# Graph attention on one core: the 32 matmuls of a pair in another order over the eight PSUM banks

## The chip, the cores and the metric

The kernel runs on one core of a Trainium2 chip. The metric is the device time in microseconds; lower is better. Nothing but this kernel runs on the chip.

## What is computed

One graph attention layer over 6144 nodes with 512 features, 8 heads of 64 outputs, and a dense 6144 x 6144 adjacency matrix of 0 and 1, with a residual:

```python
h = jnp.maximum(_layernorm(x, axis=-1), 0.0)
h = jnp.einsum('ni,hif->hnf', h, W)
s1 = jnp.einsum('hnf,hf->hn', h, a1)
s2 = jnp.einsum('hnf,hf->hn', h, a2)
scores = leaky_relu(s1[:, :, None] + s2[:, None, :], 0.2)
scores = jnp.where(adj[None] > 0, scores, NEG_BIG)
att = jax.nn.softmax(scores, axis=-1)
out = jnp.einsum('hnm,hmf->hnf', att, h)     # then heads side by side
return x + elu(out)
```

exp(leaky_relu(s1 + s2)) is one product of a row factor and a column factor where s1 + s2 is positive and another such product where it is not. So the kernel needs no score matrix: for each head it splits the adjacency matrix by the sign of s1 + s2 into two matrices of the classes b and c and multiplies each with scaled node features.

## The kernel before

Three stages prepare the data (normalised features times W, the scores s1 and s2, the adjacency mask of the first block, and the scaled features "parts" in DRAM). They take the first 388 us and are not touched. The rest is the main stage, and the change is in it.

The main stage has NS = 48 **steps**: 6 blocks of 1024 output nodes (BT = 8 tiles of 128), and 8 heads for each block. A step goes through NU = 24 **pairs** k of 2 x 128 neighbour nodes (e = 0 and 1). For one pair

- ScalarE (L805), and for seven of the 24 pairs VectorE for one of the two halves (L838), compare s1 with -s2;
- VectorE makes from the comparison and the adjacency bits the fp8 matrix b8 (L852) and then c8 (L858), each 1024 x 2 wide, in one of RING = 4 slots, and increments b_ready and c_ready;
- TensorE (L997) issues 32 matmuls: for each of the 8 output tiles t, each half e and each class, it loads a 128 x 128 piece of b8 or c8 as weights and streams one of the pair's four rows of parts (128 x 130, f16). Tile t accumulates in PSUM bank t, class b in its columns 0 to 129, class c in columns 130 to 259. The last matmul of the pair increments pair_done, which frees the ring's slot and, at the end of a step, tells VectorE that all banks are complete.

Each bank is accumulated over all 24 pairs of a step, and there are eight banks in all, so the next step needs the very banks that the last one filled. VectorE takes them out in take_sums (L875): four instructions, each multiplying two banks by their factors into SBUF. Instruction j waits for banks 2j and 2j+1 by banks_done (for j = 3 by pair_done) and increments sums_ready. The first pair of a step (opens) waits on sums_ready before it writes bank 0, 2, 4 and 6. In VectorE's own program order take_sums of a step stands behind the making of pairs 0 and 1 of the next step (SUMS_AT = 1), so that TensorE has two pairs in hand. The rest of the epilogue (L882 to L929) is spread over the pairs of the next step.

The first 39 steps also build the mask of a later block (six instructions L182 each, "masked" steps below); the last nine do not. SyncE's queue brings the rows of parts in chunks of four pairs (CH = 4, two slots, waiting on pair_done and announced by parts_ready), s1, and the adjacency rows; GpSimd's queue stores the outputs and loads x once in a block. Every order is the program's own; there is no planner.

Of the kernel before, what the change touches and what calls it, by code (L numbers as in the profile page):

```python
# [6 lines left out]
def gat_kernel(nc, x, adj, w, a1, a2, out):  # L7
# [15 lines left out]
    BT = 8  # L23
# [26 lines left out]
    with ExitStack() as ctx:  # L50
# [3 lines left out]
        def sem(name):  # L54
            return ctx.enter_context(nc.semaphore(name))

        def carve(region, at, shape, dtype, size):

            n = size
            for s in shape:  # L60
                n *= s
            piece = region[:, at:at + n].bitcast(dtype)
            if len(shape) > 1:
                names = "abcdef"[:len(shape)]
                piece = piece.rearrange(f"p ({' '.join(names)}) -> p {' '.join(names)}",
                                        **dict(zip(names, shape)))
            return piece, at + n
# [15 lines left out]
        b8, _ = carve(arena, ring_at, (RING, BN, 2), f8, 1)  # L83
        b32, ring_at = carve(arena, ring_at, (RING, BN // 2), i32, 4)
        c8, _ = carve(arena, ring_at, (RING, BN, 2), f8, 1)
# [75 lines left out]
        def own(engine, kind):  # L161

            engine.sem_inc(passed[kind], 1)
# [551 lines left out]
        banks_done = sem("banks_done")  # L715
        sums_ready = sem("sums_ready")
# [262 lines left out]
        @block.tensor  # L979
        def _(pe):  # L980
            nc.tensor.sem_inc(pair_done, PD0)

            def pair(s, g, k, opens):
                now = UG * (G * s + g) + k
                if k % CH == 0:
                    pe.wait_ge(parts_ready[k // CH], 16 * (G * s + g + 1))
                pe.wait_ge(b_ready, now + 1)
                pe.wait_ge(c_ready, RING + now + 1)
                own(nc.tensor, "pe")
                for t in range(BT):  # L990
                    if opens and t % 2 == 0:

                        pe.wait_ge(sums_ready, BT // 2 * s + t // 2 + 1)
                        own(nc.tensor, "pe")
                    for e in range(2):
                        for which, of in enumerate((b8, c8)):
                            last = nc.tensor.matmul(  # L997
                                bank[t][:, which * HALF:(which + 1) * HALF], of[:, k % RING, t * P:(t + 1) * P, e],
                                parts[:, k // CH, k % CH, e, which, :], start=opens and e == 0 and which == 0,
                                stop=False, skip_group_check=True)  # L1000
                    if t < BT - 1 and t % 2 == 1:
                        last.then_inc(banks_done, 1)
                last.then_inc(pair_done, 1)

            with pe.Fori(0, NS) as s:
                for k in range(UG):
                    pair(s, 0, k, k == 0)
                with pe.Fori(1, G) as g:
                    for k in range(UG):
                        pair(s, g, k, False)  # L1010
# [47 lines left out]
```

## Time and profile before

| | us |
|---|---|
| median of 3 runs | 2624.98 (2623.3 to 2626.73) |
| profiled execution, its own time | 2624.56 |
| its span, first to last instruction | 2623.0 |
| TensorE matmul busy | 2393.6 (91%) |
| VectorE busy | 2425.0 (92%) |
| ScalarE busy | 2280.2 (87%) |
| mean granted TensorE clock | 0.966 |

The span is that of the profiled execution, whose own time is 1.6 us more. Engines overlap, so the busy times are no terms of the time. A matmul counts as busy from its start until its results have landed; in a stream they overlap, and a stream of 220 ns matmuls can start one every 58 ns.

### The profile page before, as it was taken

How to read it: one execution, taken by the hardware profiler on the slowest of the kernel's cores; microseconds unless marked ns; L12 is line 12 of the kernel's file. 1: busy time of each engine (PE TensorE's matmuls, PEld its weight loads, DVE VectorE, ACT ScalarE, POOL GpSimd, SP SyncE). 2: the span in 40 equal slices, each digit the busy share in tenths (PEclk: the TensorE clock that was granted, in tenths of full speed). 3: DMA queues.
4: the chain of work that ended last, by engine and by line, in shares of the span. 5: the costliest groups of instructions: out<-in, count | busy, mean ns of one | idle time of the engine just before them, and what ended most of it. 6: DMA issues, size and time to landing. Idle time of an engine off the chain costs nothing.

```text
span 2623.0 us, 101394 instructions
## 1 busy us (share of the span) xinstructions
PE 2393.6 (91%) x37842; PEld 2327.1 (89%) x37842; DVE 2425.0 (92%) x3881; ACT 2280.2 (87%) x2320; POOL 90.4 (3%) x106
## 2 busy tenths in 40 slices
PE   6995009999999999999999999999999999999996
PEld 5874009999999999999999999999999999999996
DVE  5665979999999999999999999999999999999997
ACT  3443449999999999999999999999999999999995
POOL 1321000000000000000000000000000000000000
PEclk9997559999999999999999999999999999999998
DMA  6764676565656656566565575656576554423222
GB/s 188 214 208 139 211 244 177 157 170 172 170 164 218 166 163 176 158 208 190 157 169 172 170 221 157 175 159 177 157 235 163 157 169 125 150 77 89 78 77 73
DMA packets 389703, 432.65 MB, mean 165 GB/s; under 512 B 164784, under 2 KB 337200, under 8 KB 389680
## 3 DMA queue, kind: packets, MB, share of 16 engines
q1 hardware_dynamic: 382768, 407.23, 54.0%
q0 software_dynamic: 6912, 25.17, 2.6%
q8 instruction: 8, 0.13, 0.0%
q14 instruction: 15, 0.12, 0.0%
HBM read 356.25 MB, written 38.34 MB: 150 GB/s over the span
## 4 chain that ended last, share of the span: by engine, by line
PE 45%; DVE 25%; issue 11%; DVEq 5%; ACT 2%; DMA 2%; POOL 0%; ACTq 0%; SPq 0%; POOLq 0%
PE banks L997 45%; DVE arena L858 6%; DVE arena L852 6%; DVE arena L838 3%; ACT arena L805 2%; DVEq L852 2%; DVE arena L882 1%; DMA arena<-parts_dram 1%; DVE mask L182 1%; DVE scratch L641 1%; DVEq L875 1%; DVE scratch L888 1%; DVE scratch L913 1%; DVE scratch L651 1%; DVE scratch L647 1%
## 5 line engine op out<-in xcount | busy, mean ns | idle before, releaser
L997 PE MATMUL banks<-arena 128*128 128x130 f16 x36864 | 2188.5, 220 | 171.9 <-DVE arena L858 159.8
L997 PEld LDWEIGHTS banks<-arena 128*128 128x128 fp8e5 x36864 | 2157.8, 97 | 204.0 <-issue 186.1
L805 ACT ACTIVATE arena<-arena,neg_s 128x1024 int8 (+1 forms) x1968 | 2076.1, 1139 | 93.6 <-DVE arena L858 77.3
L852 DVE SCALAR_TENSOR_TENSOR arena<-arena,pattern 128x512 int32<-128x512 int32 x1152 | 860.3, 747 | 33.6 <-ACT arena L805 18.9
L858 DVE SCALAR_TENSOR_TENSOR arena<-arena 128x512 int32<-128x512 int32 x1152 | 789.9, 686 | 0.0
L838 DVE TENSOR_SCALAR arena<-arena,neg_s 128x1024 uint8 (+1 forms) x336 | 252.2, 751 | 0.0
L182 DVE TENSOR_SCALAR mask<-adj_bytes 128x1024 uint8<-128x1024 int32 x285 | 209.8, 741 | 28.2 <-DMA adj_bytes<-in_adj 18.6
L466 PE MATMUL banks<-scratch 128*128 128x264 f32 x768 | 175.0, 386 | 1.7 <-DVE scratch L326 1.7
L466 PEld LDWEIGHTS banks<-scratch 128*128 128x128 f32 x768 | 144.2, 190 | 25.7 <-issue 2.5
L875 DVE TENSOR_TENSOR arena<-banks,coef 128x520 f32<-128x520 f32 x192 | 120.7, 692 | 21.8 <-PE banks L997 21.8
L408 ACT COPY arena<-banks 128x512 f32 (+1 forms) x48 | 27.9, 582 | 76.3 <-PE banks L466 76.3
L1023 POOL DMA_DIRECT2D out<-scratch x24 | 14.7, 619 | 2166.8 <-DVE scratch L929 2166.7
L682 ACT CAST scratch<-scratch 128x1040 f16<-128x1040 f32 x32 | 34.6, 1081 | 43.1 <-DVE scratch L639 41.9
L305 POOL TENSOR_TENSOR scratch<-scratch,arena 128x512 f32<-128x512 f32 x48 | 60.3, 1256 | 157.2 <-ACT arena L408 157.2
L882 DVE TENSOR_TENSOR arena<-arena 128x1040 f32<-128x1040 f32 x48 | 59.4, 1237 | 0.1
L351 DVE COPY scratch<-banks 128x512 f32<-128x512 f32 x24 | 16.6, 691 | 42.4 <-PE banks L450 42.4
L396 ACT ACTIVATE scratch<-scratch,small 128x512 f32<-128x512 f32 x48 | 36.5, 806 | 22.2 <-DVE small L343 22.2
L450 PE MATMUL banks<-ident,scratch 128*128 128x128 f32 x192 | 28.3, 285 | 27.2 <-ACT scratch L396 26.8
L450 PEld LDWEIGHTS banks<-ident,scratch 128*128 128x128 f32 x192 | 22.1, 144 | 34.6 <-issue 18.2
L813 ACT ACTIVATE scratch<-scratch,zero_col 128x512 f32<-128x512 f32 x48 | 34.0, 707 | 13.5 <-DVE scratch L905 13.5
L682 ACT CAST adj_bytes<-scratch 128x1040 f16<-128x1040 f32 x16 | 17.3, 1081 | 22.7 <-DVE scratch L639 22.2
L639 DVE TENSOR_TENSOR scratch<-arena,fm 128x1040 f32 (+1 forms) x24 | 29.8, 1242 | 7.3 <-DVE scratch L651 4.3
(76 smaller groups left out, 472.2 us busy)
## 6 DMA issues: line engine op xcount, KB each, us to landing
arena<-parts_dram SPq DMA_DIRECT2D x288, 520.0 KB, 3.9
adj_bytes<-in_adj SPq DMA_DIRECT2D x285, 512.0 KB, 4.5
arena<-s1t_dram SPq DMA_DIRECT2D x48, 512.0 KB, 4.1
parts_dram<-scratch SPq DMA_DIRECT2D x16, 1040.0 KB, 5.0
scratch<-in_x SPq DMA_DIRECT2D x24, 512.0 KB, 5.9
scratch<-in_x POOLq DMA_DIRECT2D x24, 512.0 KB, 8.2
out<-scratch POOLq DMA_DIRECT2D x24, 512.0 KB, 5.6
parts_dram<-adj_bytes SPq DMA_DIRECT2D x8, 1040.0 KB, 4.9
```

What stands on the lines that cost most here:

```text
L182: return nc.vector.tensor_scalar(mask[:, bass.ts(chunk, AC)], rows, 0.0, float(TOP), ALU.is_gt, ALU.mult)
L305: nc.gpsimd.tensor_tensor(colsum, colsum, hx[:, bass.ds(2 * n + e, 1), :, 0:F].rearrange("p t h f -> p (t h) f"), ALU.add).then_inc(colsum ...
L450: last = nc.tensor.transpose(bank[e][:, c * P:(c + 1) * P], xin[:, k % 2, e, c * P:(c + 1) * P], ident[:])
L466: last = nc.tensor.matmul(bank[2 + 2 * e + half][:, 0:WIDE], hn_t[:, k % 2, c, e, :], w_sb[:, c, half, :], start=(c == 0), stop=(c == KC - 1))
L682: nc.scalar.copy(part(k, which, 0), of).then_inc(high_ready[which], 1)
L805: nc.scalar.activation(cmps[:, k % RING, :, e], s1b[:, bass.ds(s & 1, 1), :].rearrange("p a n -> p (a n)"), ACT.Sign, bias=neg_s2[:, 2 * k ...
L838: nc.vector.tensor_scalar(cmp8[:, k % RING, :, 1], s1b[:, bass.ds(s & 1, 1), :].rearrange("p a n -> p (a n)"), neg_s2[:, 2 * k + 1, bass.d ...
L852: nc.vector.scalar_tensor_tensor(out=b32[:, slot, :], in0=cmp32[:, slot, :], scalar=pattern32[:, bass.ds(k * H + (s & (H - 1)), 1)], in1=a ...
L858: nc.vector.scalar_tensor_tensor(out=c32[:, slot, :], in0=cmp32[:, slot, :], scalar=-1, in1=adjacency, op0=ALU.bitwise_xor, op1=ALU.bitwis ...
L875: nc.vector.tensor_tensor(sums[:, 2 * j:2 * j + 2], banks[:, 2 * j:2 * j + 2, 0:2 * HALF].rearrange("p t (x f) -> p t x f", x=2), factors, ...
L882: nc.vector.tensor_tensor(sums[:, :, 0, :], sums[:, :, 0, :], sums[:, :, 1, :], ALU.add).then_inc(classes_added, 1)
L997: last = nc.tensor.matmul(bank[t][:, which * HALF:(which + 1) * HALF], of[:, k % RING, t * P:(t + 1) * P, e], parts[:, k // CH, k % CH, e, ...
```

## The change

In pair() of TensorE's program the three loops over tile t, half e and class are turned around: the tile was the outermost, and is now the innermost. Each bank used to get its four matmuls of a pair in succession; now each of the four rows of parts goes through all eight banks in turn. The wait on sums_ready stays ahead of the first matmul on banks 0, 2, 4 and 6 of the opening pair, and the increments of banks_done stay on the last matmul of banks 1, 3 and 5, so both move with their matmuls. The number of matmuls, weight loads, waits and increments is unchanged, and no other engine's program is touched.

```diff
-                for t in range(BT):
-                    if opens and t % 2 == 0:
-
-                        pe.wait_ge(sums_ready, BT // 2 * s + t // 2 + 1)
-                        own(nc.tensor, "pe")
-                    for e in range(2):
-                        for which, of in enumerate((b8, c8)):
+                for e in range(2):
+                    for which, of in enumerate((b8, c8)):
+                        for t in range(BT):
+                            if opens and e == 0 and which == 0 and t % 2 == 0:
+
+                                pe.wait_ge(sums_ready, BT // 2 * s + t // 2 + 1)
+                                own(nc.tensor, "pe")
                             last = nc.tensor.matmul(
                                 bank[t][:, which * HALF:(which + 1) * HALF], of[:, k % RING, t * P:(t + 1) * P, e],
                                 parts[:, k // CH, k % CH, e, which, :], start=opens and e == 0 and which == 0,
                                 stop=False, skip_group_check=True)
-                    if t < BT - 1 and t % 2 == 1:
-                        last.then_inc(banks_done, 1)
+                            if e == 1 and which == 1 and t < BT - 1 and t % 2 == 1:
+                                last.then_inc(banks_done, 1)
                 last.then_inc(pair_done, 1)
```

## Rows read from the trace of the kernel before

**Rows 1.** The page: span, busy time and share, instructions.

```profile
span 2623.0 us, 101394 instructions
PE 2393.6 (91%) x37842; PEld 2327.1 (89%) x37842; DVE 2425.0 (92%) x3881; ACT 2280.2 (87%) x2320; POOL 90.4 (3%) x106
```

**Rows 2.** Two whole masked steps and two without masks, from take_sums to take_sums.

```profile
core 0: us, PE busy (x) PEld busy (x) DVE busy (x) ACT busy (x) POOL busy (x), PEclk, DMA share, GB/s
1221.71:1267.81 46.10, 45.63 (x773) 44.96 (x771) 45.71 (x74) 43.35 (x43) 0.00 (x0) 1.00 0.62 159
1267.81:1313.92 46.11, 45.58 (x772) 44.91 (x770) 45.72 (x76) 44.43 (x44) 0.00 (x0) 1.00 0.59 168
2237.90:2283.39 45.49, 45.42 (x772) 44.89 (x770) 42.47 (x69) 44.02 (x44) 4.63 (x8) 1.00 0.44 128
2283.39:2328.87 45.48, 45.41 (x772) 44.88 (x770) 42.44 (x69) 44.20 (x44) 0.00 (x0) 1.00 0.40 128
```

**Rows 3.** Waits in the main stage: engine and line, awaited; total us, times, longest.

```profile
PE banks L997 <- DVE arena L858: 13.8, 34, 0.6
...
PE banks L997 <- DMA arena<-parts_dram: 6.9, 4, 1.9
```

**Rows 4.** Matmuls alone in 16 us of two steps without a wait.

```profile
1225.20:1241.20 16.00, 16.00 (x278) 16.00 (x276) 1.00 0.80 166
1243.00:1259.00 16.00, 16.00 (x278) 16.00 (x276) 1.00 0.57 166
```

**Rows 5.** The matmuls of the second stretch: duration in ns, min/median/max.

```profile
L997 PE MATMUL banks<-arena x278: 217/220/223, 1242.8 to 1259.0; 128*128 128x130 f16 x139
```

**Rows 6.** Timeline of VectorE from one step to the next: start, us, idle before.

```profile
1221.71 2.52 DVE L875 TENSOR_TENSOR arena<-banks,coef 128x520 f32<-128x520 f32 x4 [0.99 <-PE banks L997]
1224.15 0.74 DVE L852 SCALAR_TENSOR_TENSOR arena<-arena,pattern 128x512 int32<-128x512 int32 x1
1224.81 0.75 DVE L838 TENSOR_SCALAR arena<-arena,neg_s 128x1024 uint8 x1
1225.47 0.68 DVE L858 SCALAR_TENSOR_TENSOR arena<-arena 128x512 int32<-128x512 int32 x1
```

**Rows 7.** Timeline of the weight loads there.

```profile
1220.41 1.91 PEld L997 LDWEIGHTS banks<-arena 128*128 128x128 fp8e5 x32
1222.53 3.52 PEld L997 LDWEIGHTS banks<-arena 128*128 128x128 fp8e5 x53 [0.21 <-issue]
```

**Rows 8.** The chain of waits ahead of take_sums (DVEq: VectorE's sequencer).

```profile
1218.99 2.12 PE banks L997 x36
1221.11 0.03 issue
...
1221.37 0.21 DVEq L875
...
1221.67 0.04 issue
1221.71 0.07 DVE arena L875
```

**Rows 9.** All take_sums instructions; the last four, at the kernel's end.

```profile
L875 DVE TENSOR_TENSOR arena<-banks,coef x192: 682/691/707, 433.5 to 2603.1; 128x520 f32<-128x520 f32 x192
...
2601.32 2.52 DVE L875 TENSOR_TENSOR arena<-banks,coef 128x520 f32<-128x520 f32 x4 [4.53 <-PE banks L997]
```

**Rows 10.** TensorE's wait in the middle of a masked step.

```profile
1242.22 7.98 PE L997 MATMUL banks<-arena 128*128 128x130 f16 x134 [0.40 <-DVE arena L858]
```

**Rows 11.** Its four waits for rows of parts, one in each of four blocks.

```profile
813.46 2.78 PE L997 MATMUL banks<-arena 128*128 128x130 f16 x29 [1.90 <-DMA arena<-parts_dram]
...
1184.97 3.20 PE L997 MATMUL banks<-arena 128*128 128x130 f16 x52 [1.54 <-DMA arena<-parts_dram]
...
1555.17 2.03 PE L997 MATMUL banks<-arena 128*128 128x130 f16 x32 [1.84 <-DMA arena<-parts_dram]
...
1925.13 4.07 PE L997 MATMUL banks<-arena 128*128 128x130 f16 x67 [1.57 <-DMA arena<-parts_dram]
```

**Rows 12.** Around the first of them: PE busy, weight loads busy, granted clock.

```profile
811.00:812.00 1.00, 0.56 (x10) 0.38 (x7) 1.00 1.08 368
812.00:813.00 1.00, 0.00 (x0) 0.00 (x0) 1.00 1.00 388
813.00:814.00 1.00, 0.54 (x10) 0.57 (x11) 1.00 1.55 236
...
815.00:816.00 1.00, 1.00 (x12) 1.00 (x10) 0.50 1.28 291
...
818.00:819.00 1.00, 1.00 (x21) 1.00 (x19) 1.00 1.04 367
...
814.10:817.50 3.40, 3.40 (x35) 3.40 (x33) 0.50 1.02 203
...
818.00:2600.00 1782.00, 1762.40 (x29735) 1737.99 (x29733) 1.00 0.54 155
```

## The prediction

> **What bounds the kernel now.** I read the busy times first. TensorE, VectorE and ScalarE are all at 87 to 92% [rows 1], so shares do not decide; the period of a step does. I therefore cut the main stage from one take_sums to the next. A step without masks lasts 45.49 us and TensorE's matmuls are busy for 45.42 of them, while VectorE has 3 us to spare: TensorE is the bound. A masked step lasts 46.1 us with VectorE busy for 45.7: there both are tight [rows 2].
>
> Next, the pace of an undisturbed stream: 278 matmuls touch a stretch of 16 us, and as each lasts 0.22 us they started within 16.22 us, one every 58.35 ns [rows 4, 5]. A pair of 32 is 1.867 us, 24 pairs are 44.8 us. So 0.7 us of an unmasked step of 45.49 us is not stream, and as no wait inside it is listed for TensorE, it sits at the joint between two steps.
>
> The joint is the place of the change. The chain of waits shows the matmul that completes bank 1, the eighth of the last pair, ending at 1221.11; VectorE's sequencer then needs until 1221.71 before the first take_sums instruction starts [rows 8]. The four instructions of 0.69 us take 2.52 us together, so they follow at 0.61 us each [rows 6]. The first ends at 1222.40, and weights for the next step's bank 0 are loaded from 1222.53, 0.13 us later [rows 7]. Eight matmuls take 0.47 us, less than 0.61, so in the opening pair TensorE follows VectorE two banks at a time. But when the last instruction frees banks 6 and 7, only eight matmuls of that pair are left. The eviction of 2.5 us lies under 24 matmuls of the old step and 24 of the new one, which is why the joint costs just 0.7 us.
>
> **What the change does to the joint.** *At its front*: bank 1 is now complete with matmul 26 of the last pair and not with the eighth. 18 matmuls x 58.35 ns = 1.05 us. The start of take_sums moves by that, relative to the matmul stream; the 0.60 us of sequencer behind the wait stays. The other three increments come 0.12 us apart, faster than VectorE's 0.61, so they cost nothing more. *At its back*: the first eight matmuls of the opening pair now visit all eight banks, so the seventh waits for the fourth take_sums instruction. After it 26 matmuls of the pair are left, not eight: again 18 x 58.35 ns = 1.05 us. Together 2.10 us for each joint. Nothing on TensorE can be done meanwhile: the stream is in order, and the opening pair's other 24 matmuls stand behind the blocked one.
>
> The new period by TensorE is 45.49 + 2.10 = 47.59 us. That is more than VectorE's 45.7 us of work in a masked step and ScalarE's 44 [rows 2], so every step becomes TensorE's, masked or not.
>
> **What is given back.** In most masked steps TensorE stands before pair 10 until VectorE has made c8: 0.40 us idle [rows 10], 34 waits in all, 13.8 us [rows 3]; in start-to-start terms 0.16 us more each (220 ns duration less 58 ns pace), so 0.56. VectorE resumes its pairs behind take_sums 1.05 us later than before, TensorE 2.10 us later, so VectorE gains 1.05 us of lead, more than the 0.56 it lacked: these waits go. Likewise the four waits for rows of parts. That load is triggered by the end of the last pair, which does not move, and is needed before pair 4, which comes 2.10 us later; the waits cost 1.54 to 1.90 + 0.16, at most 2.06 [rows 11]. They just vanish. Both are already in the statement that every period becomes 47.59. The ring of four slots takes nothing back: with two pairs made ahead, VectorE needs the slots of the opening pair only four pairs on, and is later there by half of what TensorE is.
>
> **The sum without the clock.** The first take_sums starts at 433.5, the last group at 2601.32 [rows 9]: 47 periods in 2167.8 us, 46.12 on average. After: 47 x 47.59 = 2236.7, so +68.9. The first and the last group also move by 1.05 us against the matmuls ahead of them, once: +70.0. (By parts: 47 x 2.10 = 98.7, less 34 x 0.56 = 19.0, less 7.5 for the parts, less 1.6 for the dip that followed one of these, gives 70.6 + 1.05; the two agree within 2 us.)
>
> **The clock.** The price of a dip is in this trace. After the longest of these waits the granted clock fell to 0.50 for 3.4 us, 0.6 us after the matmuls had resumed [rows 12]. At the half clock, 1.2 GHz, 35 matmuls of 0.315 us touch those 3.4 us, about 31 to 32 starts, which take 1.8 us at 2.4 GHz: a dip costs 1.6 us. The three other waits, 1.54 to 1.84 us, brought none: from 818 to 2600 us the clock is at 1.00 throughout [rows 12]. The new joint is as thin as those: from the end of the old step's stream VectorE takes 1.05 us longer to free bank 0, TensorE then issues two matmuls every 0.61 us, and only after 3.1 us does it stream again, eight matmuls in that time. One in four by the four waits would be 12 dips; about a third of each would fall on time that TensorE waits anyway. I take 12 x 1.0 = +12 us, with 0 and 47 x 1.6 = 75 as the ends.
>
> The Trainium skill (TensorE: Matmul & The Clock Gate, "A second HAM failure mode: psum-queue depth-cycling") says that a kernel cycling through PSUM banks can leave TensorE small idle times between groups of matmuls, often enough for its clock to swing between half and full. This trace agrees as far as one dip after four waits goes; by that rule the joints would add towards 75 us, without it nothing.
>
> **The pace of a matmul.** The trace has no matmul stream in the new order. In the present one, three of four matmuls go to the bank of the one before; then none does. Durations in the clean stretch run from 217 to 223 ns around 220 [rows 5], so at most 3 ns hang on the kind of a matmul: -3 or +3 ns x 36864 = -110 or +110 us as bounds. The weights, rows and banks visited are the same, each as often, so I take 0. The skill's same page ("Back-to-back issue gap") gives N / 2.4 + 2.5 ns for an isolated matmul at full clock, 56.7 ns here against 58.35 in the row; if the new order reached that, an estimate would be -61 us.
>
> **Forecast.** 2624.6 (the profiled execution's own time; the median is 0.4 higher) + 70 + 12 = 2706.6, with the median 2707 us.
>
> **Rivals.**
> *No dips*: everything as above, 2695. For it: three of four similar waits brought none.
> *A dip at most joints*: 2695 + 40 to 75 = 2735 to 2770. For it: with eight matmuls in 3.1 us the joint is emptier than the stretch of one wait of 1.5 us between full streams.
> *The pace falls because every matmul changes bank*: +1 to 3 ns, +37 to 110 us on top, 2745 to 2815. Against it: nothing in the rows says that a change of bank costs.
> *The pace rises* (the other side): if repeated accumulation into one bank is what keeps the pace above its best, a saving of more than 82 us / 36864 = 2.2 ns of the 3 ns bound makes the kernel faster; at 3 ns 2597.
> *The joint is not longer* (the change does nothing): if the waits on sums_ready had ended long before TensorE came, it would be free. Against it: loading resumes 0.13 us behind the first instruction's end.
>
> **How the numbers follow.** Chances: forecast with few dips, none included, 0.66; many dips 0.18; slower pace 0.07; a pace faster by 0.5 to 2 ns 0.04, which leaves it slower than before; joint not longer 0.02; faster by pace 0.03. A measurement of this kernel tells about 0.2%, 5 us, from no change: faster 0.03, same 0.02, slower 0.95. The range, 2682 to 2762, runs from a slightly faster pace without dips to dips at nine joints in ten; what is left out is about 2 in 10.
>
> **What would show it.** In the trace after: take_sums to take_sums 47.6 us in masked and unmasked steps alike (plus 1.6 where a dip falls); VectorE idle about 1 us more ahead of L875; take_sums in 2.5 us as before; the waits of TensorE on L858 at pair 10 and on parts_dram gone; 278 matmuls per 16 us; dips of the clock only at joints. Wrong would be: a period near 46 (nothing lost), a count other than 278 (the pace), or the clock at 0.50 outside the joints.

## The result, and the profile after

The changed kernel takes 2700.66 us (median of 4 runs, 2698.46 to 2703.11), the kernel before 2624.51 us in the same comparison. The ratio is 1.0289 (95% interval 1.0272 to 1.0307): 76 us slower. The forecast was 2707 us, in a range of 2682 to 2762.

The total is close, but two terms behind it were wrong, in opposite directions. The rows show both.

First the page, against [rows 1]; then the windows from take_sums to take_sums, a masked step and two without masks, against [rows 2].

```profile
span 2696.9 us, 101394 instructions
...
PE 2396.6 (89%) x37842; PEld 2330.3 (86%) x37842; DVE 2431.1 (90%) x3881; ACT 2279.9 (85%) x2320; POOL 90.6 (3%) x106
```

```profile
1337.66:1385.45 47.79, 45.70 (x768) 45.08 (x768) 45.81 (x75) 44.43 (x44) 0.00 (x0) 0.96 0.60 161
2484.49:2532.30 47.81, 45.69 (x768) 45.10 (x768) 42.82 (x68) 44.17 (x44) 0.00 (x0) 0.96 0.27 78
2342.32:2388.74 46.42, 44.29 (x768) 43.71 (x768) 42.49 (x69) 41.45 (x42) 0.00 (x0) 1.00 0.31 97
```

The work is the same and the engines' busy times hardly moved; the steps are longer. Masked steps and steps without masks now take the same 47.8 us, as forecast, but for another reason than forecast: their granted clock is 0.96 on average. The third row is a step in which no dip of the clock fell: 46.42 us, where the forecast had 47.59.

The timeline of TensorE at a joint, and the chain of waits ahead of take_sums, against [rows 7, 8]:

```profile
1383.30 1.87 PE L997 MATMUL banks<-arena 128*128 128x130 f16 x30
1386.30 0.27 PE L997 MATMUL banks<-arena 128*128 128x130 f16 x2 [1.13 <-DVE arena L875]
1386.90 0.27 PE L997 MATMUL banks<-arena 128*128 128x130 f16 x2 [0.33 <-DVE arena L875]
1387.51 0.30 PE L997 MATMUL banks<-arena 128*128 128x130 f16 x2 [0.33 <-DVE arena L875]
1388.11 3.12 PE L997 MATMUL banks<-arena 128*128 128x130 f16 x28 [0.30 <-DVE arena L875]
```

```profile
1383.75 1.10 PE banks L997 x19
1384.84 0.03 issue
...
1385.11 0.21 DVEq L875
...
1385.40 0.04 issue
1385.45 0.07 DVE arena L875
```

The joint is what the prediction described: TensorE stands idle for 1.13 us, then issues two matmuls for each take_sums instruction, 0.61 us apart, and streams again only when the fourth is done. The sequencer's 0.6 us between the completed bank and L875 is unchanged (1384.84 to 1385.45), and the four instructions take 2.52 us as before:

```profile
1385.45 2.52 DVE L875 TENSOR_TENSOR arena<-banks,coef 128x520 f32<-128x520 f32 x4 [1.59 <-PE banks L997]
```

The waits on L858 and on parts [rows 3] give way to the waits on take_sums, 180 of them between 440 and 2600 us. VectorE in turn waits ahead of take_sums 44 times there, 74.7 us in all, where it had waited 12 times, 16.2 us:

```profile
PE banks L997 <- DVE arena L875: 93.6, 180, 1.1
DVE arena L875 <- PE banks L997: 74.7, 44, 2.4
...
PE banks L997 <- DMA arena<-parts_dram: 1.1, 1, 1.1
```

What was not foreseen is in the two next views: windows of matmuls around this joint (as [rows 12]), and two windows of 16 us of undisturbed stream (as [rows 4]).

```profile
1385.00:1386.00 1.00, 0.17 (x3) 0.00 (x0) 1.00 0.95 320
1386.00:1387.00 1.00, 0.37 (x4) 0.26 (x4) 1.00 0.92 279
1387.00:1388.00 1.00, 0.48 (x4) 0.13 (x2) 0.81 0.99 348
1388.00:1389.00 1.00, 0.89 (x9) 0.92 (x10) 0.50 1.14 307
...
1390.00:1391.00 1.00, 1.00 (x13) 1.00 (x11) 0.50 1.46 207
...
1392.00:1393.00 1.00, 1.00 (x21) 1.00 (x19) 1.00 1.27 290
```

```profile
1393.00:1409.00 16.00, 16.00 (x285) 16.00 (x283) 1.00 0.47 131
2495.00:2511.00 16.00, 16.00 (x286) 16.00 (x283) 1.00 0.24 67
```

The clock falls to 0.50, that is from 2.4 to 1.2 GHz, while the opening pair is still short of work, and stays there for 3.4 us, in which the rest of the opening pair runs. The clock's records hold 45 such dips for 47 joints, all of them at joints. And the pace is faster: 285 or 286 matmuls touch 16 us, where it was 278, and a count other than 278 was one of the prediction's own signs of being wrong. 16.22 us / 285.5 = 56.8 ns instead of 58.35.

### The profile page after: what moved, and what is told of

It reads as the page before. It is cut to its first block, busy times and chain, and to the rows that moved or that the text cites. A ratio compares the mean times of both kernels' runs of the same rounds, so it can differ in the third digit from the quotient of the medians.

```text
span 2696.9 us, 101394 instructions
## 1 busy us (share of the span) xinstructions
PE 2396.6 (89%) x37842; PEld 2330.3 (86%) x37842; DVE 2431.1 (90%) x3881; ACT 2279.9 (85%) x2320; POOL 90.6 (3%) x106
## 4 chain that ended last, share of the span: by engine, by line
PE 75%; DVE 6%; issue 4%; DVEq 2%; ACT 1%; DMA 1%; ACTq 0%; POOL 0%; SPq 0%; POOLq 0%
PE banks L997 75%; DVE arena L875 2%; ACT arena L805 1%; DVEq L875 1%; DVE scratch L641 1%; DMA arena<-mask 1%; DVE scratch L651 1%; DVE scratch L647 1%; DVE adj_bytes L651 0%; DVE adj_bytes L647 0%; DVEq L852 0%; DMA arena<-parts_dram 0%; DMA arena<-s1t_dram 0%; DVE arena L858 0%; DVE arena L852 0%
## 5 line engine op out<-in xcount | busy, mean ns | idle before, releaser
L858 DVE SCALAR_TENSOR_TENSOR arena<-arena 128x512 int32<-128x512 int32 x1152 | 790.2, 686 | 0.0
L875 DVE TENSOR_TENSOR arena<-banks,coef 128x520 f32<-128x520 f32 x192 | 120.9, 692 | 84.7 <-PE banks L997 84.5
```

What stands on the lines that cost most here:

```text
L858: nc.vector.scalar_tensor_tensor(out=c32[:, slot, :], in0=cmp32[:, slot, :], scalar=-1, in1=adjacency, op0=ALU.bitwise_xor, op1=ALU.bitwis ...
L875: nc.vector.tensor_tensor(sums[:, 2 * j:2 * j + 2], banks[:, 2 * j:2 * j + 2, 0:2 * HALF].rearrange("p t (x f) -> p t x f", x=2), factors, ...
```

## The experiments

All times were taken beside runs of the kernel before on the same chip. "Period" is from take_sums to take_sums. "Dips" counts the falls of the granted clock to 0.50 between the first and the last take_sums.

**The joint alone, and its two halves.** Four kernels choose the order by pair. `opens` is the first pair of a step, `closes` the last; by_tile is the old order, by_row the new one. Where `closes` is used, TensorE's inner loop is written out, 24 pairs in its code for 16. The lines that go with it (the lists of the orders, and which matmul is a bank's first and last) are left out here.

```diff
-                for e in range(2):
-                    for which, of in enumerate((b8, c8)):
-                        for t in range(BT):
+                for t, e, which in (by_tile if opens else by_row):             # opening pair old
+                for t, e, which in (by_tile if closes else by_row):            # last pair old
+                for t, e, which in (by_tile if opens or closes else by_row):   # joint old
+                for t, e, which in (by_row if opens or closes else by_tile):   # joint new
```

Opening pair old:

> Only the opening pair of a step goes tile by tile again; all other pairs, the last one of a step included, go row by row. Theory (the joint costs 1.05 us at its front and 1.05 us at its back, and the dips of the clock come from the thin back): the back part goes, the dips go with it, and with the faster pace of 56.8 ns a step without masks takes 45.4 us, a masked one about 46.2 because VectorE bounds it; in all 2620 to 2640 us. Rival (the dips and the loss come from the order inside all pairs, not from the joint): about 2695 to 2700 us, with dips still in nearly every step.

Last pair old:

> Only the last pair of a step goes tile by tile again; the opening pair and all others go row by row. Theory: the front part of 1.05 us goes, take_sums starts under 24 matmuls as before, but the opening pair still waits for the fourth take_sums instruction: a step without masks takes 45.4 us when no dip falls in it. The thin stretch shrinks from 3.1 us to about 2, so dips become rare: 2620 to 2645 us. Rival (dips come with any opening that visits all banks first): dips in most steps and 2670 to 2690 us.

Joint old, middle new:

> The last and the opening pair of each step go tile by tile, the 22 others row by row. Theory: the joint costs nothing more than before, and only the faster pace of the 22 pairs (56.8 for 58.35 ns, 1.1 us a step) is left: steps without masks 44.4 us for 45.49, masked steps held by VectorE near 46.0; no dips but those of waits for parts; 2605 to 2620 us, faster than the kernel before. Rival (the pace gain is itself an effect of the idle joints, TensorE having rested): the pace is back at 58.35 ns and the time at 2625.

Joint new, middle old:

> The reverse of the last: only the last and the opening pair go row by row, the 22 others tile by tile at the old pace. Theory: joint loss of 2.10 us as in the changed kernel, period without a dip 47.5 us, against 46.4 with the fast pace. Dips fall in fewer steps, since each step is longer, and the time is 2695 to 2710. If all joints dipped as in the changed kernel, 47 x 1.1 us more than it: about 2750. Rival (no joint loss, the row order as such is slow): near 2630.

| kernel | us | ratio (95% interval) | period masked / without masks | dips |
|---|---|---|---|---|
| before | 2625.38 | 1 | 46.1 / 45.49 | 1 |
| changed | 2700.66 | 1.0289 (1.0272 to 1.0307) | 47.79 / 47.8 | 45 |
| opening pair old | 2634.87 | 1.0040 (1.0028 to 1.0052) | 46.47 / 45.64 | 1 (of 6.8 us) |
| last pair old | 2624.43 | 0.9998 (0.9988 to 1.0008) | 46.12 or 47.0 / 45.41 | 13 |
| joint old | 2610.26 | 0.9949 (0.9932 to 0.9965) | 46.11 / 44.63 | 1 |
| joint new | 2704.21 | 1.0305 (1.0285 to 1.0326) | 47.51 or 48.8 / 47.51 or 49 | 12 |

Two steps without a dip, one masked and one not, in windows of the kernel with only the joint new:

```profile
1340.03:1387.54 47.51, 45.39 (x768) 44.80 (x768) 45.81 (x75) 44.42 (x44) 0.00 (x0) 1.00 0.59 159
...
2490.20:2537.71 47.51, 45.38 (x768) 44.80 (x768) 42.63 (x69) 44.20 (x44) 0.00 (x0) 1.00 0.27 78
```

This kernel is the forecast's own case: old pace, new joint. Its period without a dip is 47.51 us, where the forecast had 47.59, the same in masked steps and in those without; it has 12 dips, where 12 were guessed (from four waits, so that the exact count is chance); and it takes 2704 us, where 2707 were forecast. Two pairs of 24 in the new order cost as much as the whole change. With both in the old order and all 22 others in the new, the kernel is 0.5% faster than before.

Each half costs its share. In steps without masks, over the 44.63 us of the kernel with the old joint, the late front costs 1.0 us (45.64) and the late back 0.8 (45.41), and both 1.8 (46.4, the changed kernel without a dip). That is somewhat under 2 x 18 x 56.8 ns = 2.04. The likely reason is that in the kernel with the old joint ScalarE has become tight (44.09 us busy of 44.63), so that its period is not TensorE's alone: between 2200 and 2580 us its VectorE waits 17 times for ScalarE, 9.6 us in all, and in the kernel before, in the same stretch of time, 7 times, 3.5 us:

```profile
1353.43:1399.53 46.10, 44.77 (x770) 43.87 (x768) 45.71 (x75) 44.42 (x44) 0.00 (x0) 1.00 0.59 167
2408.65:2453.28 44.63, 44.51 (x772) 43.82 (x770) 42.37 (x68) 44.09 (x44) 0.00 (x0) 1.00 0.28 83
...
DVE arena L852 <- ACT arena L805: 9.6, 17, 0.7
```

The rivals in the expectations fall: the faster pace doesn't depend on idle joints (it stays with the old joint), and dips come with the new joint, not with the new order in the middle. How many come is another matter. The joint of the kernel with only the joint new is idle exactly as the changed kernel's, yet only 12 of its 47 joints dip. Here is one that did not, and the granted clock over it:

```profile
1388.39 0.27 PE L1003 MATMUL banks<-arena 128*128 128x130 f16 x2 [1.12 <-DVE arena L875]
1388.99 0.27 PE L1003 MATMUL banks<-arena 128*128 128x130 f16 x2 [0.33 <-DVE arena L875]
...
1387.54:1392.00 4.46, 2.62 (x38) 2.21 (x39) 4.46 (x8) 3.00 (x3) 0.00 (x0) 1.00 0.97 264
```

With the last pair old the dips did not vanish, as all but one did with the opening pair old: 13 remained, each in an otherwise 46.1 us masked step that then took 0.9 longer.

**Idleness as the cause of the dips.** If it is, work added to the joint must make the kernel faster. The changed kernel gets 20 matmuls behind the last pair and 6 behind each of the first three pairs of banks of the opening pair, into PSUM columns that nothing reads.

```diff
+            def idle(t, k):
+                return nc.tensor.matmul(bank[t][:, 2 * HALF:2 * HALF + HALF], b8[:, k % RING, 0:P, 0],
+                                        parts[:, k // CH, k % CH, 0, 0, :], start=False, stop=False, ...)
...
+                    if opens and len(seen) in (2, 4, 6) and t % 2 == 1 and which == 0 and e == 0:
+                        for _ in range(6):
+                            idle(0, k)
...
+                if closes:
+                    for _ in range(20):
+                        last = idle(BT - 1, k)
                 last.then_inc(pair_done, 1)
```

First try:

> The changed kernel with work added: 20 more matmuls behind the last pair of a step (into unused columns of bank 7) and six more behind each of the first three pairs of banks of the opening pair (into unused columns of bank 0), 38 a step, all of which lie where TensorE waits for take_sums. The output is the same. Theory (the dips come from TensorE standing nearly idle at the joint, and cost 1.1 to 1.4 us a step): no dips, masked steps near 46.7 and steps without masks at 46.4 to 46.5 us, 2645 to 2660 us, so the kernel gets some 45 us faster by doing more. Rival (the loss is the wait for take_sums alone and the clock only follows): 2700 us or more, by up to 38 x 0.057 x 47 = 102.

It took 2962 us, ratio 1.1272 (1.1241 to 1.1303), which neither theory had. The timeline of TensorE at a joint, and the line of the instruction queue:

```profile
1293.31 1.30 PE L990 MATMUL banks<-arena 128*128 128x130 f16 x20
1302.74 0.38 PE L1008 MATMUL banks<-arena 128*128 128x130 f16 x2 [8.14 <-issue]
```

```profile
q8 instruction: 434, 7.11, 1.1%
```

The wait of 8.14 us has no engine behind it ("issue"), and TensorE's instructions came in 434 packets, 7.11 MB, where the kernel with the old joint, which has the same written-out loop but not the 38 matmuls, has 10 packets. So this run tells of the length of the loop's code and nothing of the dips. The next three have 16 pairs in the code, as many as the kernel before (the expectation below says 17, a miscount), by another nesting of the loops:

```diff
-                for k in range(UG):                 # 24 pairs written out
-                    pair(s, 0, k, k == 0)
-                for g in range(1, G):
-                    for k in range(UG):
-                        pair(s, g, k, False, g == G - 1 and k == UG - 1)
+                pair(s, 0, 0, True)
+                with pe.Fori(0, G - 1) as g:
+                    for k in range(1, UG):
+                        pair(s, g, k, False)
+                    pair(s, g + 1, 0, False)
+                for k in range(1, UG):
+                    pair(s, G - 1, k, False, k == UG - 1)
```

Both fillings:

> The same 38 extra matmuls a step as in the kernel filled before, but with TensorE's loop written so that 17 pairs instead of 24 stand in its code: that kernel's TensorE waited up to 8 us for its own instructions, with 434 packets on the instruction queue for 10. Theory (the dips come from TensorE standing nearly idle at the joint): no dips, few instruction packets, steps of 46.4 to 46.7 us, 2645 to 2660 us. Rival (the loss is the wait alone): the extra matmuls gain nothing, 2700 us or more.

Only behind the last pair:

> Only the 20 extra matmuls behind the last pair, in the wait for the first take_sums instruction; the opening pair issues two matmuls in 0.61 us as in the changed kernel. Theory: the stretch of near idleness falls from 3.1 to about 2 us, few or no dips: 2645 to 2665 us. If the thin opening pair alone suffices for a dip: near 2700 us.

Only in the opening pair:

> Only the 3 x 6 extra matmuls in the opening pair; the wait of 1.3 us behind the last pair stays empty. Theory: as one idle wait of 1.3 us is shorter than the waits of 1.5 to 1.8 us for parts that brought no dip in the kernel before: no dips, 2645 to 2655 us. If waits of that size suffice: near 2700 us.

| changed kernel with | us | ratio to before (95% interval) | period masked / without | dips |
|---|---|---|---|---|
| 38 extra matmuls a step | 2640.89 | 1.0062 (1.0045 to 1.0079) | 46.47 / 46.42 | 0 |
| the 20 at the front | 2641.67 | 1.0062 (1.0045 to 1.0078) | 46.47 / 46.42 | 0 |
| the 18 at the back | 2643.17 | 1.0066 (1.0050 to 1.0083) | 46.47 / 46.42 | 0 |

Windows of a masked step and one without masks, both fillings:

```profile
1315.27:1361.74 46.47, 46.47 (x810) 45.89 (x807) 45.80 (x74) 44.43 (x44) 0.00 (x0) 1.00 0.59 166
2431.34:2477.76 46.42, 46.42 (x809) 45.86 (x807) 42.48 (x68) 44.20 (x44) 0.00 (x0) 1.00 0.27 80
```

1824 more matmuls make the kernel 60 us faster than the changed one. So the dips cost about 60 us, and either filling alone suffices against them. The wait itself stays, and the faster pace pays for most of it, so that 16 us are left.

These three kernels differ from the changed one in the nesting of the loops too, and no run has that nesting without a filling. What speaks against the nesting as the cause is that it leaves the joint alone: each kernel with one filling keeps the other half of the joint as it was. The first line is the wait ahead of the opening pair with only its back filled, the second the wait for the second take_sums instruction with only the front filled:

```profile
1366.81 0.27 PE L1008 MATMUL banks<-arena 128*128 128x130 f16 x2 [1.12 <-DVE arena L875]
...
1365.11 0.27 PE L1008 MATMUL banks<-arena 128*128 128x130 f16 x2 [0.33 <-DVE arena L875]
```

And the kernel with the opening pair old, whose loops are nested as before, keeps the same wait of 1.13 us at the front and has a single dip, 10.8 us behind a joint; the one of the kernel before stands 11.4 us behind a joint. The front matters as well: with the last pair old the opening pair is thin and TensorE still waits 0.7 us ahead of it in masked steps, and there are 13 dips; with the front filled it is as thin, that wait is gone, and there are none (these two differ in the nesting too).

**The pace.** Which change from matmul to matmul costs 1.5 ns? In the old order the bank is repeated in three of four matmuls, and the row of parts is another each time.

Two banks at a time:

> All pairs go two tiles at a time: for each two banks that take_sums frees together, the four rows of parts in turn, each through both banks. Joint as before the change (bank 1 complete after eight matmuls, eight matmuls behind the last wait). Bank changes with every matmul, row of parts with every second. Theory 'bank' (the pace of 56.8 ns comes from no matmul following one in its own bank): pace 56.8 in all 24 pairs, steps without masks 44.4 us, 2605 to 2612 us. Theory 'row' (a change of the row, of the weight source or of the column half costs 2 to 4 ns): half of the changes are left, pace 57.5, steps without masks 44.9 us, 2610 to 2616 us.

All banks in turn and another row each time:

> All pairs go through all eight banks in turn, as in the changed kernel, but with another row of parts, weight source and column half at every matmul. Theory 'bank': pace 56.8 ns and the time of the changed kernel, 2700 us. Theory 'row': pace back at 58.3 to 58.4 ns, and a step of 47.5 us with few dips, 2700 to 2710 us.

One row for all:

> The kernel before (tile by tile) with the first row of parts streamed in all 32 matmuls of a pair; the other three rows are left out of the computation. Weights, banks and column halves are as before. Theory 'bank': pace 58.35 ns as before. Theory 'row' in the narrow sense (a new row in the stream costs): pace 56.8 ns or less. If it stays at 58.35, the weight source and the column half are left.

```diff
+            by_two = [(2 * j + t, e, w) for j in range(BT // 2) for e in range(2) for w in range(2) for t in range(2)]
+            diagonal = [(i % 8, ((i // 8 + i) % 4) // 2, ((i // 8 + i) % 4) % 2) for i in range(32)]
...
-                                parts[:, k // CH, k % CH, e, which, :], start=...   # tile by tile
+                                parts[:, k // CH, k % CH, 0, 0, :], start=...       # one row
```

| order | another bank | another row | pace, ns |
|---|---|---|---|
| before (tile by tile) | 8 of 32 | 32 of 32 | 58.4 |
| diagonal | 32 of 32 | 32 of 32 | 58.2 |
| two banks at a time | 32 of 32 | 16 of 32 | 57.4 |
| changed (row by row) | 32 of 32 | 4 of 32 | 56.8 |
| tile by tile, one row | 8 of 32 | 0 | 56.6 |

The pace is the mean distance of the starts in undisturbed pairs. It follows the column of the rows, nearly linearly (about 1.7 ns for each change of the row), and not that of the banks: the diagonal order turns the banks as the changed kernel does and is as slow as the old order, and the old order with one row is as fast as the changed kernel. The one-row kernel leaves three of the four rows out of the sum, but weight source and column half still vary in it, so they are not it either. The durations of the matmuls in clean stretches of 16 us, of one row, and of the diagonal order (as [rows 5]):

```profile
L1003 PE MATMUL banks<-arena x281: 217/220/220, 2419.8 to 2436.0; 128*128 128x130 f16 x141
```

```profile
L1003 PE MATMUL banks<-arena x279: 217/220/223, 2499.8 to 2516.0; 128*128 128x130 f16 x140
```

With one row the matmuls of 223 ns are gone. Why another row costs that, the runs don't tell.

Two banks at a time took 2614.16 us, ratio 0.9962 (0.9948 to 0.9976), steps without masks 44.88 us: 'row' had 44.9. The diagonal order took 2703 us in its one run, with a period of 47.43 us and 14 dips; one row 2608 us in its one run.

## Why the prediction was right, and where it was not

**The joint's front and back** (18 matmuls each, 1.05 us): right. With the old pace in the middle the period became 47.51 for 47.59 us; the two pairs in the new order ran at the faster pace themselves, which is 64 x 1.54 ns = 0.1 us. Take_sums starts later because bank 1 is complete later, and the sequencer's 0.6 us and the 2.52 us of the four instructions stayed.

**What is given back**: right. TensorE's waits on L858 are gone, and so are the four on parts (the one of 1.1 us that is listed falls at another place, at 2333 us); masked steps and others have one period. In sum the longer joints, less what they give back, cost 47 x 47.51 - 2167.8 = 65 us, for a forecast of 68.9 in the 47 periods (70 in all).

**The pace of a matmul**: the first step that failed. "The weights, rows and banks visited are the same, each as often, so I take 0": what counts is not how often each row is streamed but how often it changes. The pace went to 56.8 ns. The bounds of 3 ns from [rows 5] held it, but I connected the question with the bank, and the runs put it on the row. A pace faster by 0.5 to 2 ns had a chance of 0.04. What it is worth follows from the kernel with both fillings, which has no dips: it ran 2185.4 us from the first take_sums to the last, where 47 x 47.51 = 2233, so -48 us. All 36864 matmuls at 1.54 ns would be 57; of these some 5 are already in the 47.51 (the two pairs of the joint), 1 lies outside the 47 periods, and 2 are lost in masked steps, which take 46.47 for 46.42. The Trainium skill (TensorE: Matmul & The Clock Gate, "Back-to-back issue gap") gives for an isolated matmul N / 2.4 + 2.5 ns, an estimate of 56.7 ns here, and the one-row kernel runs at 56.6.

**The clock**: the second. The price of a dip was right in size, their number was not: 45 and not 12. The changed kernel ran 2244.2 us from the first take_sums to the last, the one with both fillings 2185.4, so the dips are worth 59 us, 1.3 each; 1.0 net and 1.6 gross were forecast, and +12 us in all. The guess of one joint in four came near in the two kernels with a period of 47.4 to 47.5 us (12 and 14 dips), and not in the changed one; four waits were too few to rest it on. The changed kernel agrees with what the Trainium skill (TensorE: Matmul & The Clock Gate, "A second HAM failure mode: psum-queue depth-cycling") says of small idle times between groups of matmuls and a clock that swings: it fell at 45 of 47 joints.

So 65 - 48 + 59 = 76 us, where 70 + 0 + 12 = 82 was forecast. The mechanism at the joint was right, but the total stayed in the range only because the two misses, -48 for 0 and +59 for +12, cancelled, and that is luck: with the faster pace and no dips the kernel takes 2641 us, under the 2682 at which the range begins.

Why the same joint dips 12 times of 47 in one kernel and 45 times in the other stays open. The changed kernel's steps settle on 47.79 us whether masked or not. Where only the joint is new, 47.51 us is the rule, and in the masked stretch one step in four to six takes 48.8. That three kernels with different dips (changed, joint new, diagonal) end within 4 us of each other may mean that the length of a step and the dips are coupled; no run tests it.

**The rivals.** *Dips at most joints* came true in number, but stood at 2735 to 2770 because it was added to the old pace. *Pace rises* came true by 1.5 ns; the point from which the kernel would be faster, 2.2 ns, was not reached, and even without dips it is 16 us slower than before (2641). *Joint not longer* and *pace falls* are refuted.

## What to carry to other kernels

Where one engine evicts accumulators while the next round fills them, the order inside the first and the last group decides how much of the eviction is covered; put the bank outermost there, whatever the order elsewhere. Where operands are equal otherwise, keep the streamed operand and change the weights: here that is 1.5 ns of 58 for each matmul, and joined with the old order at the joints it gives 2610 us, 0.5% under the kernel before. When a wait of TensorE grows, price the clock's dips too, which cost nearly as much here as the longer joints (59 and 65 us), and test for them by filling the wait with matmuls that nobody reads.

## What the runs showed of the hardware that was not expected

- A matmul of 130 columns with weights of its own starts every 56.6 ns if the streamed row stays, and every 58.2 to 58.4 if it changes each time; with another bank at every matmul instead of at one in four it is 58.2 for 58.4.
- 1.13 us of idleness followed by three groups of two matmuls 0.61 us apart brought the clock to 1.2 GHz for 3.4 us in 45 of 47 cases. In the kernel with the old pace between its joints the same gaps did so in 12 of 47. With 20 extra matmuls in the first gap, or 6 in each of the later ones, there was no dip at all.
- A loop of TensorE with 24 pairs of 32 matmuls in its code (and as many weight loads) ran with 10 instruction packets. With 38 matmuls more it had 434 packets and waits of up to 8.3 us; the same 38 in a loop with 16 pairs in its code, 9 packets and no such wait.
